# A graph attention layer on one core: groups of 512 destination rows instead of 1,024, and x on two DMA queues

**Profile.** One profiled execution on the slowest core, in us unless ns is written; L12 is line 12 of the kernel. 1 busy time (PEld: TensorE's weight loads), 2 busy tenths in 40 slices (PEclk: granted clock), 3 DMA queues, 4 the chain that ended last, 5 costly groups with the idle time before them and its releaser, 6 DMA issues.

```text
span 967.5 us, 7185 instructions
## 1 busy us (share of the span) xinstructions
PE 932.8 (96%) x2401; PEld 435.2 (45%) x2401; DVE 846.6 (88%) x968; ACT 506.0 (52%) x239; POOL 52.0 (5%) x73
## 2 busy tenths in 40 slices
PE   8668999999999999999999999999999999999994
PEld 8433444444444444444444444444444444444442
DVE  4857989899988998889988998989988899889993
ACT  2438455547455465626654565455646375644701
POOL 4502000000000000000000000000000000000000
PEclk9789999999999999999999999999999999999998
DMA  9999999999999999999999999999999999999500
GB/s 263 328 238 282 346 347 348 348 278 312 346 314 299 259 353 302 333 295 262 352 331 323 258 314 340 325 289 275 341 316 321 286 285 337 310 299 273 169 1 25
DMA packets 280076, 281.16 MB, mean 291 GB/s; under 512 B 9840, under 2 KB 276208, under 8 KB 280032
## 3 DMA queue, kind: packets, MB, share of 16 engines
q1 hardware_dynamic: 138752, 136.59, 50.5%
q10 hardware_dynamic: 138448, 135.48, 50.3%
q0 software_dynamic: 2832, 8.56, 2.6%
HBM read 276.37 MB, written 4.23 MB: 290 GB/s over the span
## 4 chain that ended last, share of the span: by engine, by line
PE 94%; DVE 1%; ACT 1%; issue 1%; ACTq 1%; DMA 0%; POOLq 0%; POOL 0%; DVEq 0%
PE acc L925 45%; PE acc L932 45%; PE turned L948 1%; ACT mask_sb L424 1%; PE turned L863 1%; PE acc L873 1%; DVE pt L660 1%; DMA a_sb<-in_L_gnn_a_dram 0%; PE turned L873 0%; ACTq L293 0%; DVE mask_t L632 0%; ACTq L276 0%; DVE whv L563 0%; PE acc L893 0%; PE turned L850 0%
## 5 line engine op out<-in xcount | busy, mean ns | idle before, releaser
L660 DVE SCALAR_TENSOR_TENSOR pt<-rho,q,mask_t 128x1024 f32<-128x1024 f32 x512 | 638.5, 1278 | 73.2 <-PE acc L932 72.2
L424 ACT ACTIVATE mask_sb<-adj_sb 128x4096 uint8<-128x4096 int32 x126 | 451.5, 3611 | 365.4 <-DVE mask_t L632 332.7
L925 PE MATMUL acc<-pt,whv 128*128 128x512 f32 x1024 | 526.2, 596 | 13.0 <-DVE pt L660 13.0
L932 PE MATMUL acc<-pt,whv 128*128 128x512 f32 x1024 | 524.9, 595 | 0.0
L925 PEld LDWEIGHTS acc<-pt,whv 128*128 128x128 f32 x1024 | 194.2, 191 | 252.9 <-issue 232.2
L932 PEld LDWEIGHTS acc<-pt,whv 128*128 128x128 f32 x1024 | 195.5, 191 | 246.4 <-issue 246.4
L632 DVE STREAM_TRANSPOSE mask_t<-mask_sb 128x1024 uint32<-128x1024 uint32 x128 | 158.4, 1238 | 16.1 <-ACT mask_sb L424 15.7
L385 POOL DMA_DIRECT2D out_dram<-o_sb x28 | 14.9, 537 | 539.4 <-ACT o_sb L488 539.2
L488 ACT ACTIVATE o_sb<-y,shift,rstd 128x128 f32<-128x128 f32 x62 | 24.8, 480 | 2.4 <-DVE shift L708 2.3
L368 POOL TENSOR_TENSOR whv<-whv,v 128x512 f32<-128x512 f32 x16 | 20.9, 1340 | 36.4 <-DVE whv L613 26.1
L474 ACT COPY ht<-acc 128x512 f32<-128x512 f32 x8 | 4.6, 574 | 34.3 <-PE acc L925 34.0
(11 more groups left out here) (83 smaller groups left out, 114.2 us busy)
## 6 DMA issues: line engine op xcount, KB each, us to landing
adj_sb<-in_adj_dram ACTq DMA_DIRECT2D x252, 512.0 KB, 13.7
adj_sb<-in_adj_dram SPq DMA_DIRECT2D x252, 512.0 KB, 13.5
rho<-rho_dram POOLq DMA_DIRECT2D x7, 512.0 KB, 7.5
out_dram<-o_sb POOLq DMA_DIRECT2D x28, 128.0 KB, 5.6
x_sb<-in_x_dram SPq DMA_DIRECT2D x16, 128.0 KB, 8.4
adj_sb<-in_adj_dram SPq DMA_DIRECT2D x8, 256.0 KB, 10.9
adj_sb<-in_adj_dram ACTq DMA_DIRECT2D x8, 256.0 KB, 10.1
x_sb<-in_x_dram POOLq DMA_DIRECT2D x8, 128.0 KB, 7.3
```

The lines of the kernel that those rows point to most:

```text
L424: nc.scalar.activation(words, bits, ACT.Relu, scale=MASK_SCALE).then_inc(mask_ready, 1)
L660: nc.vector.scalar_tensor_tensor(out=pt[:, n % PR, :], in0=rho[:, g % 2, :], scalar=q[:, t:t + 1], in1=mask_bytes[w % MT][:, :, k], op0=AL ...
L925: first = nc.tensor.matmul(acc[g % 2][:, 0, :], whv[:, t, 0:D], pt[:, n % PR, 0:HF], start=t == 0, stop=t == RT - 1)
L932: nc.tensor.matmul(acc[g % 2][:, 1, :], whv[:, t, 0:D], pt[:, n % PR, HF:GR], start=t == 0, stop=t == RT - 1).then_inc(pt_used, 1)
```

**Timings so far.**

| | before |
|---|---|
| time, median of 3 runs | 969.99 us (969.72 to 971.51) |
| the profiled execution | 969.29 us, span 967.5 us |
| TensorE (PE) busy | 932.8 us, 96% of the span |
| VectorE (DVE) busy | 846.6 us, 88% |
| ScalarE (ACT) busy | 506.0 us, 52% |
| GpSimd (POOL) busy | 52.0 us, 5% |
| DMA | 281.16 MB, mean 291 GB/s |

**Computes.**

```python
# x (8192, 128), adj (8192, 8192) of zeros and ones, W (128, 128), a (256,), all float32
Wh = x @ W
e_src = Wh @ a[:128]
e_dst = Wh @ a[128:]
e = leaky_relu(e_src[:, None] + e_dst[None, :], 0.2)
mask = (adj > 0) | eye(8192)
e = where(mask, e, -9e15)
alpha = softmax(e, axis=1)
h = alpha @ Wh
out = layernorm(x + h, axis=-1)        # eps 1e-5, no affine part
```

**Change tried.** Groups have 512 rows, so there are 16 of them; numerators, masks after transposition, sums and the residual work are half as wide and twice as many. A slot of adj is still 512 rows by 1,024 columns, but one slot now serves one group alone. The rings of adj, masks and numerators have 5, 3 and 10 places. x comes in 16 pieces of 512 rows, by turns on the queues of SyncE and ScalarE, each with a semaphore of its own; before, GpSimd's queue had a quarter. The first 48 column tiles' scores, not 40, come from the projection, and the rest from products on GpSimd alone. The products of W with a are made on VectorE, not by matmuls. In the last group each tile's matmul is made in two halves of 256 columns, into different banks.

```diff
-    G = H * K
-    GR = G * P
+    TB = H * K
+    BR = TB * P
+    NB = N // BR
+    GR = K * P
     NG = N // GR
-    NC = NG
-    CQ = GR // Q
+    NC = NB
+    CQ = BR // Q
...
-    AR = 4
-    MB = 2
+    AR = 5
+    MB = 3
     MT = 2
-    PR = 5
+    PR = 10
...
-    EARLY = 40
-    PRODUCTS = 4
-    HELD = 13
+    EARLY = 48
+    ES = EARLY // K
+    PRODUCTS = NX - ES
+    HELD = 15
...
-    LAST = PR
+    LAST = 8
+    HALF = GR // 2
...
+        def load_x(queue, t):
+            queue.dma_start(x_sb[:, t, :, :].rearrange("p k d -> p (k d)"), x_rows[t // H, t % H]).then_inc(x_in[t], 16)
+
+        def load_adj(queue, s, b):
+            n, h, c = s // NC // H, s // NC % H, s % NC
+            queue.dma_start(adj_sb[quadrant(b), s % AR, :, :],
+                            adj_rows[n, h, :, :, c * BR + b * CQ:c * BR + (b + 1) * CQ]).then_inc(adj_in[s % AR], 16)
...
-            for n in range(NG):
-                load_x(nc.sync, n, range(2), x_in[n])
-            for half in range(H):
-                for s in range(H):
-                    load_adj_half(nc.sync, s, half, range(2))
-            for s in range(H, SLOTS):
+            for t in range(0, NX, 2):
+                load_x(nc.sync, t)
+            for s in range(SLOTS):
                 if s >= AR:
                     sp.wait_ge(mask_ready, s - AR + 1)
-                load_adj(nc.sync, s, range(2))
...
-            for n in range(NG):
-                load_x(nc.scalar, n, range(2, 3), x_in[n])
-
-            def load_next(s):
+            for t in range(1, NX, 2):
+                load_x(nc.scalar, t)
+
+            def load_next(s, quadrants=range(2, Q)):
...
+            load_next(0)
             for t in range(HELD - 1):
                 copy_x(t)
-                if 1 <= t < 9:
-                    load_adj_half(nc.scalar, (t - 1) // 2 % H, (t - 1) // (2 * H), range(2 + (t - 1) % 2, 3 + (t - 1) % 2))
-                elif t == 9:
+                if t == 6:
+                    load_next(1, range(2, 3))
+                elif t == 7:
+                    load_next(1, range(3, Q))
+                elif t == 11:
+                    mask_half(0)
+                elif t == 12:
                     load_next(2)
...
                 pe.wait_ge(pt_ready, n + 1)
-                aggregate_first(n)
-                aggregate_second(n)
...
+                nc.tensor.matmul(acc[g % 2][:, :], whv[:, t, 0:D], pt[:, n % PR, :],
+                                 start=t == 0, stop=t == RT - 1).then_inc(pt_used, 1)
+
+            def aggregate_half(n, half):
                 g, t = n // RT, n % RT
...
+                columns = slice(half * HALF, (half + 1) * HALF)
+                if t == 0:
+                    pe.wait_ge(ht_ready, g - 1)
+                pe.wait_ge(pt_ready, n + 1)
+                last = nc.tensor.matmul(last_ps[half][:, columns], whv[:, t, 0:D], pt[:, n % PR, columns],
+                                        start=t == 0, stop=t == RT - 1)
```

More of the change, by code:

```diff
@@ L134, in gat_resnorm_kernel @@
         w_std = sb("w_std", [P, 2], fp32)
[L138 to L142, removed]
+        xt = [ht[:, :], y.rearrange("p k d -> p (k d)"), o_sb.rearrange("p k d -> p (k d)"), rho[:, 1, :]]
+        products = [pt[:, PR - PRODUCTS + k, :].rearrange("p (k d) -> p k d", k=K) for k in range(PRODUCTS)]
+        x_rows_sb = x_sb.rearrange("p (n h) k d -> p n (h k) d", h=H)
         e_row = adj_sb[:, 0:2, :, :].rearrange("p s m c -> p (s m c)")
@@ L254, in gat_resnorm_kernel @@
         w_out = sem("w_out")
[L257 to L259 removed]
+        SLOTS = NG * NC
+        TILES = NG * RT
+        O_ALL = 16 * (NG - 1)
+        O_LAST = 16 * 2 * 2
         PARTS = NG + 1
@@ L266, in tiles_of, with span_of, store_half @@
             if p < NG - 1:
-                return range(G)
-            return range((p - NG + 1) * K, (p - NG + 2) * K)
+                return range(K)
+            return range((p - NG + 1) * K // 2, (p - NG + 2) * K // 2)
+        def span_of(p):
+            return slice(tiles_of(p)[0], tiles_of(p)[-1] + 1)
         def group_of(p):
             return min(p, NG - 1)
[L274 to L295, removed]
+        def load_x(queue, t):
[4 more added lines that the diff above has]
+                            adj_rows[n, h, :, :, c * BR + b * CQ:c * BR + (b + 1) * CQ]).then_inc(adj_in[s % AR], 16)
+        def store_half(queue, p, pair):
+            columns = slice((p - NG + 1) * HALF, (p - NG + 2) * HALF)
+            queue.dma_start(out_rows[NB - 1, H - 1, 2 * pair:2 * pair + 2, :, columns],
+                            o_sb[pair * 2 * S:(pair + 1) * 2 * S, :, :].rearrange("p k d -> p (k d)")[:, columns]
+                            ).then_inc(o_last, 16)
         block = ctx.enter_context(nc.Block())
@@ L383, in store @@
                 pool.wait_ge(o_ready, g + 1)
[L384 to L387, removed]
+                pool.dma_start(out_rows[g // H, g % H], o_sb.rearrange("p k d -> p (k d)")).then_inc(o_out, 16)
             spread_rho(1)
-            for g in range(NG):
+            for g in range(NG - 1):
                 if g + 2 < NG:
                     spread_rho(g + 2)
[L393 to L399, removed]
+                store(g)
         @block.scalar
         def _(act):
+            act.dma_start(a_row.rearrange("p k d -> p (k d)"), a_dram.unsqueeze(0).broadcast_to([P, 2 * D])
+                          ).then_inc(a_in, 16)
             act.dma_start(w_sb[:, :], w_dram).then_inc(w_in, 16)
-            with nc.allow_non_contiguous_dma(reason="a_dst and a_src as columns"):
-                for k in range(2):
-                    act.dma_start(a_sb[:, k:k + 1], a_dram[(1 - k) * D:(2 - k) * D].unsqueeze(1)).then_inc(a_in, 16)
-            for n in range(NG):
-                load_x(nc.scalar, n, range(2, 3), x_in[n])
-            def load_next(s):
+            for t in range(1, NX, 2):
+                load_x(nc.scalar, t)
+            def load_next(s, quadrants=range(2, Q)):
                 if s < SLOTS:
@@ L456, in _, with take_last_sums @@
             copy_x(HELD - 1)
+            mask_half(1)
+            mask(1)
             load_next(3)
[L458 to L460 removed]
             for t in range(HELD, NX):
                 copy_x(t)
+            load_next(4)
             mask(2)
[L464 to L467 removed]
+            load_next(5)
+            load_next(6)
             def take_sums(g):
[L471 removed]
+                act.wait_ge(pt_used, (g + 1) * RT)
                 if g > 0:
[L473 to L476 removed]
+                    act.wait_ge(turned_ready, g)
+                nc.scalar.copy(ht[:, :], acc[g % 2][:, :]).then_inc(ht_ready, 1)
+            def take_last_sums(half):
+                if half == 0:
+                    act.wait_ge(turned_ready, NG - 1)
+                    act.wait_ge(half_summed, 1)
+                else:
+                    act.wait_ge(pt_used, TILES)
+                columns = slice(half * HALF, (half + 1) * HALF)
+                nc.scalar.copy(ht[:, columns], last_ps[half][:, columns]).then_inc(ht_ready, 1)
             def std_of(p):
[L479 removed]
                 act.wait_ge(var_ready, p + 1)
[L481 removed]
+                nc.scalar.activation(std[:, span_of(p)], mv[:, span_of(p), 1], ACT.Sqrt,
+                                     bias=eps_sb[:, :]).then_inc(std_ready, 1)
             def normalise(p, tiles):
@@ L489, in normalise @@
                                                 scale=rstd[:, a:a + 1])
-                return last
-            for s in range(4, SLOTS):
+                last.then_inc(o_ready, 1)
+            for s in range(3, SLOTS):
                 mask(s)
-                g, at = s // (NC * H), s % (NC * H)
-                if g > 0 and at == 5:
+                load_next(s + AR - 1)
+                g, c = s // NC, s % NC
+                if s == 4:
+                    act.wait_ge(above_ready, 1)
+                    act.wait_ge(consts_ready, 1)
+                    nc.scalar.activation(rho_col[:, 0:RT], above[:, :], ACT.Exp,
+                                         scale=-(1.0 - SLOPE)).then_inc(rhocol_ready, 1)
+                elif g > 0 and c == 3:
                     take_sums(g - 1)
-                elif g > 0 and at == 10:
+                elif g > 0 and c == 4:
                     std_of(g - 1)
-                elif g > 0 and at == 13:
-                    normalise(g - 1, range(G)).then_inc(o_ready, 1)
-            take_sums(NG - 1)
+                elif g > 0 and c == 6:
+                    normalise(g - 1, range(K))
+            take_last_sums(0)
             std_of(NG - 1)
-            normalise(NG - 1, tiles_of(NG - 1)).then_inc(o_ready, 1)
+            normalise(NG - 1, tiles_of(NG - 1))
             act.wait_ge(o_ready, NG)
-            act.dma_start(out_rows[:, NG - 1, 3, 0, :],
-                          o_sb[quadrant(3), 0:K, :].rearrange("p k d -> p (k d)")).then_inc(o_last, 16)
+            store_half(nc.scalar, NG - 1, 1)
+            take_last_sums(1)
             std_of(NG)
```

(87 more changed lines are left out.)

345 lines of the change are left out of this document (140 added, 205 removed).

**After the run.** Change in run time: +39.8%.

The kernel after takes 1355.48 us (median of 4 runs, 1351.98 to 1362.82), the kernel before 969.89 us. The ratio is 1.398, 95% interval 1.392 to 1.404.

A forecast was written before the change was run, and what follows sets the result against it. TensorE was taken to bound the kernel from about 80 us on, with that stage level; some 7 us saved at the beginning and about 3 in the last part gave 970 - 10 = 960 us, range 945 to 985.

The forecast's parts named there:

- the steady stage: From about 80 us on: TensorE about 56 us per 512-row group, VectorE 55.5; length level within a few microseconds.
- is waited for in finer pieces: At the beginning: waiting for x in smaller pieces, one of the reasons given for some 7 us less mask waiting.
- A 512-wide numerator: VectorE's short numerator operation after about 80 us: about 0.66 us, on a line between 128-wide and 1024-wide costs.
- 64 tiles: TensorE's work for a group of 512 rows: two passes per tile at 0.429 us each, 54.9 us.
- The strongest way to the other side: Numerators at 0.70 us make VectorE the bound, 58.5 us per group, ending near 1,000 us; slower overall had chance 0.35.
- Its milder case: Only half of VectorE's extra 2.5 us in each of 16 groups shows, ending at 985 us.
- the start: Before about 80 us: one adj slot needed, five ring slots and finer x pieces save some 7 us.
- mask waits: VectorE's early waits for masks while adj catches up: some 7 of 15.7 us expected to go.
- The end: Last part of 256 columns rather than 512, with no GpSimd store behind it: about 3 us saved.

**Why the prediction was wrong.**

**The main cause.** The change loads x in pieces whose outermost dimension is four, so each load runs on four of the 16 DMA engines (four landings a piece instead of 16; a DMA share of 0.24). x lands at 58.4 us instead of 18.5. The loads of adj start meanwhile, and four engines lag in them from the first slot on: twelve landings of each of that slot's loads come together, between 30.6 and 52.2 us, and the four others of each only from 57.2 us on, when x is done. From then on adj runs at about 220 GB/s, where this kernel takes 307 to 314 when TensorE is kept busy (measured with both shapes below changed), so it becomes bound by DMA. With x loaded in pieces of 32 partitions, and each group's store, which had the same four-long shape, split likewise, the kernel took 962.06 us instead of 1355.48. Both were needed: changing x alone gave 1148.34 us, the stores alone 1358.84.

**The step that failed.** The prediction had the steady stage bounded by TensorE, with VectorE just behind, and took the supply of adj for given beyond the first tiles: it put nothing for the DMA there. The bytes and the loads of adj were indeed nearly the same. What was left out is the shape of the two transfers beside them, and what a transfer on four engines does to a stream that shares these engines: 220 GB/s instead of a mean of 291 before. The sentence that x "is waited for in finer pieces" counted as a gain what is the loss. A second link was missed, too: ScalarE issues half of the loads, and two of them held it for 8.88 to 11.04 us in the steady stage, where two took 1.27 to 3.46 before (between 500 and 540 us). Masks and copies of sums stand behind that, and TensorE waited 302.7 us for those copies. No run moved these issues to another engine, so what this link adds to the low rate is not known.

**What keeps the rate low.** That the lag stays until the queues run empty is borne out by what ended it: waiting for all of x before adj started gave 1109.83 us, and a pause of both queues once in each group gave 1031.18 us with both four-long shapes left in. In that run the rate went from 219 GB/s through the first pause to 344. Three things stay open. Why a packet of 1,024 bytes takes about 82 ns rather than 52 to 67 when the engines are apart: reading the same addresses for every slot changed nothing (1353.93 us), and one contiguous stretch for each load helped in part (1224.58 us) but also made the packets larger. What the stores do: split up, they gained 186 us in this kernel once x was changed, while four-long stores alone cost the kernel before nothing (971.08 us); whether it is their shape or their size was not separated. And what brings the low rate back late: it came back after about 390 us where adj had only waited for x, and after about 300 us in the kernel before with x alone four-long (1084.04 us), where no group's store is.

**What was right.** The compute side came out as sized. A 512-wide numerator was put at about 0.66 us and starts every 0.652; 64 tiles were put at 54.9 us of TensorE and took 55.67. A steady stage as long as before was forecast, and with both shapes changed it is: from an eighth of TensorE's multiplications to fifteen sixteenths of them it takes 725.8 us, against 726.8 before. The strongest way to the other side, a numerator of 0.70 us, was the wrong rival. (Its milder case was added up wrongly, too: half of 16 times 2.5 us on top of 960 is 980, not 985.)

**What was sized wrongly in the part that held.** With both shapes changed the time is 962.06 us, near the 960 that were predicted, but not by the sum as it stood. Of its 10 us the start was to give 7, because the first multiplication needs one slot and because mask waits go. The first multiplication of numerators is not earlier: its first record ends at 39.7 us, 39.6 before. VectorE's mask waits vanish altogether, 15.7 us to none. TensorE is 12.6 us ahead of the kernel before after a thirty-second of its multiplications (76.2 us, 88.8 before), but only 7.6 after an eighth (163.8, 171.4 before); VectorE is then busy for the whole stretch from 60 to 100 us. So the start gives about the 7 us that were put down. The end was to give 3 and gave nothing. In the mended kernel, the one with both shapes changed, the last matmul of the sums ends at 943.84 + 2.32 = 946.2 us of a span of 960.2, so the end takes 14.0 us. Before, it ended at 951.25 + 2.74 = 954.0 of 967.5, which is 13.5. The line of the kernel before, then those of the mended one:

```profile
951.25 2.74 PE L932 MATMUL acc<-pt,whv 128*128 128x512 f32 x6
```

```profile
943.84 2.32 PE L890 MATMUL proj<-pt,whv 128*128 128x256 f32 x10
...
947.51 1.36 ACTq L292 DMA_DIRECT2D out_dram<-o_sb  x1
948.91 0.37 ACT L469 COPY ht<-proj 128x256 f32<-128x256 f32 x1 [1.43 <-issue]
949.43 0.68 PE L907 MATMUL turned<-turn,ht 128*128 128x129 f32 x4 [3.27 <-ACT ht L469]
```

The sums of the last part are ready at 946.2, and their copy waits for ScalarE, which normalises and stores the part before; 1.43 us of that is the issue of a store.

**What to carry to other kernels.**

Before you count bytes, read the outermost dimension of each transfer's pattern: one of four used four DMA engines of sixteen here, and the harm was less to that transfer than to the stream that ran beside it, for the rest of the kernel. When no compute engine is the bound and the DMA share is full, compare the rate with the best slice of another run; if the packets are slow, a wait that lets all queues run empty tells a lasting lag from a lack of bandwidth. Look, too, at how long an engine takes to issue its loads when others wait for its results: here two loads held ScalarE for up to 11.04 us (moving them elsewhere was not tried).

**What was not expected of the hardware.**

- The DMA can stay at a low rate: 220 GB/s and about 82 ns for a packet of 1,024 bytes from about 60 us until the loads end, with every DMA engine shown as taken. The same loads run at 51 to 60 ns and up to 351 GB/s in the mended kernel.
- A pause of the queues ends it (219 GB/s, then 173 in the slice of the first pause, then 344), and with a pause in each group it did not come back. Where adj had waited only once, for x, the low rate came back after about 390 us.
- Even in the kernel before, the landings of one slot spread more and more, from 6.3 us in the first eighth of the run to 14.3 in the last, without a loss of time.
- Four stores of 64 KB with 32 partitions outermost landed in 5.3 us each (median from issue) in the mended kernel, the single one of 256 KB with four outermost in 10.8 in the kernel after.
